# Feed-forward stage with FP4 rounding: two steps that round x take an earlier place in the order of VectorE and GpSimd

## The edit

In GpSimd's order `x_round(r + 2)` stands ahead of `inverse_deviation(r - 2)`, where it stood behind it. In VectorE's order `x_add(r + 2)` stands ahead of `h_scale(r - 1)` and `statistics(r - 2)`, where it stood behind both. No instruction is added, removed or altered.

```diff
         def body(r, par):                      # GpSimd
             if exists(r - 1):
                 h_round(r - 1, 1 - par)
+            if exists(r + 2):
+                x_round(r + 2)
             if exists(r - 2):
                 inverse_deviation(r - 2)
-            if exists(r + 2):
-                x_round(r + 2)
         rounds(pool, body)
...
             if exists(r):                      # VectorE
                 h_measure(r, par, range(0, 1))
+            if exists(r + 2):
+                x_add(r + 2)
             if exists(r - 1):
                 h_scale(r - 1, 1 - par)
             if exists(r - 2):
                 statistics(r - 2)
-            if exists(r + 2):
-                x_add(r + 2)
             if exists(r):
                 h_measure(r, par, range(1, 6))
         rounds(dve, body)
```

## The program it belongs to

```python
def fp4_quant_dequant(x):                     # blocks of 16 along the last dimension
    xb = x.reshape(shape[:-1] + (shape[-1] // BLOCK, BLOCK))
    scale = jnp.maximum(jnp.max(jnp.abs(xb), axis=-1, keepdims=True) / 6.0, 1e-12)
    idx = jnp.searchsorted(_MID, jnp.abs(xb / scale))
    return (_GRID[idx] * jnp.sign(xb) * scale).reshape(shape)

def _L1_ffn_ref(x, w_gate, w_up, w_down):     # x: 32 x 256 tokens of 128; weights 352 x 128, 128 x 352
    gate = fp4_linear(x, w_gate)              # fp4_linear rounds both operands, then multiplies
    y = fp4_linear(x, w_up)
    h = jax.nn.silu(gate) * y
    return fp4_linear(h, w_down)

x = _layernorm(x + _L1_ffn_ref(x, L1_ffn_w_gate, L1_ffn_w_up, L1_ffn_w_down), axis=-1)
```

## Baseline

| what | value |
|---|---|
| median of 3 runs | 2431.27 us (2427.14 to 2432.6) |
| the profiled execution's own time | 2429.41 us |
| its span in the trace | 2427.6 us |
| PE busy (TensorE matmuls) | 2166.0 us, 89% |
| DVE busy (VectorE) | 2013.5 us, 83% |
| ACT busy (ScalarE) | 1856.4 us, 76% |
| POOL busy (GpSimd) | 1504.2 us, 62% |

### Profiler output for the unedited kernel

How to read it: one execution, slowest core, us unless ns; L and a number is a source line. 1 busy time by engine, 2 the same in 40 slices (tenths; PEclk the granted TensorE clock), 3 DMA queues, 4 the chain that set the end, 5 groups by cost and what they waited for, 6 DMA issues and landing times. The chain is left out here.

```text
span 2427.6 us, 62276 instructions
## 1 busy us (share of the span) xinstructions
PE 2166.0 (89%) x23041; PEld 1475.8 (61%) x23041; DVE 2013.5 (83%) x4692; ACT 1856.4 (76%) x5081; POOL 1504.2 (62%) x1153
## 2 busy tenths in 40 slices
PE   6999999999999999988975899999999999667785
PEld 3666666666666666658964566666666666435554
DVE  4777777777777877766777999999999999989995
ACT  4777877777777777764665699999999999635443
POOL 3344433444333465532367799999999999835553
PEclk9999999999999999999997899999999999878887
DMA  3011001111000011122336688888888888500000
GB/s 94 20 24 24 18 21 24 22 24 24 19 22 18 13 26 27 25 89 75 94 93 153 132 190 189 188 189 192 187 192 186 194 183 194 113 1 18 14 18 22
DMA packets 216943, 203.40 MB, mean 84 GB/s; under 512 B 79649, under 2 KB 145730, under 8 KB 216642
## 3 DMA queue, kind: packets, MB, share of 16 engines
q1 hardware_dynamic: 212546, 191.02, 35.1%
q0 software_dynamic: 4096, 8.40, 1.2%
HBM read 167.38 MB, written 31.98 MB: 82 GB/s over the span
## 5 line engine op out<-in xcount | busy, mean ns | idle before, releaser
L1270 POOL TENSOR_TENSOR hs<-hs,c_rep 128x1024 f32<-128x1024 f32 x256 | 601.7, 2374 | 27.2 <-DVE hs L1484 27.0
L1484 DVE TENSOR_TENSOR_SCAN hs<-decay,ps_bx 128x1024 f32<-128x1024 f32 x256 | 576.0, 2271 | 1.6 <-issue 1.6
L518 ACT ACTIVATE probs<-neg_s,neg_max 128x256 f32<-128x256 f32 x1024 | 512.3, 503 | 67.7 <-DVE neg_max L609 67.4
L609 DVE CUSTOM_DVE_ANT_0 neg_s<-clipped,ps_rel 128x256 f32<-128x256 f32 x1024 | 368.9, 416 | 167.9 <-DVE clipped L598 138.2
L1405 ACT ACTIVATE decay<-rep,a_sb 128x255 f32<-128x255 f32 x1024 | 432.0, 500 | 31.1 <-DVE hs L1484 27.1
L526 ACT COPY probsT<-ps_T 128x512 f32<-128x512 f32 x512 | 294.4, 575 | 163.4 <-PE ps_T L771 163.4
L598 DVE TENSOR_SCALAR clipped<-ps_qk 128x1024 f32<-128x1024 f32 x256 | 312.1, 1219 | 88.6 <-PE ps_qk L747 83.8
L1643 PE MATMUL ps_bx<-ident_s,w_bx 128*128 128x128 f32 x2048 | 278.5, 280 | 100.6 <-DVE hs L1484 40.8
L1643 PEld LDWEIGHTS ps_bx<-ident_s,w_bx 128*128 128x128 f32 x2048 | 235.0, 143 | 148.7 <-DVE hs L1484 63.9
L747 PE MATMUL ps_qk<-kT,arena 64*128 64x256 f32 x2048 | 293.2, 405 | 5.5 <-DVE clipped L598 3.5
L758 PE MATMUL ps_rel<-rel_sb,arena 64*32 64x256 f32 x8192 | 281.7, 383 | 6.0 <-POOL arena L422 6.0
(11 more groups left out here) (263 smaller groups left out, 3856.8 us busy)
## 6 DMA issues: line engine op xcount, KB each, us to landing
rep<-d_dram SPq DMA_DIRECT2D x128, 1024.0 KB, 7.8
q_c<-q_dram SPq DMA_DIRECT2D x512, 8.0 KB
d_dram<-delta SPq DMA_DIRECT2D x64, 128.0 KB, 2.7
rows_by_expert<-cum SPq DMA_DIRECT2D x20, 256.0 KB, 2.3
rows<-rows_by_expert SPq DMA_DIRECT2D x20, 256.0 KB
outputs_by_expert<-y_st SPq DMA_DIRECT2D x20, 256.0 KB
arena<-in_moe_packed_w SPq DMA_DIRECT2D x1, 4624.0 KB, 15.0
x_st<-in_attn_x SPq DMA_DIRECT2D x32, 128.0 KB, 2.1
```

The source lines that it names most:

```text
L518: last = nc.scalar.activation(probs[:, u % 2, n], neg_s[:, u % 2, n], ACT.Exp, scale=-1.0, bias=neg_max[:, u % 2, n:n + 1], accum_out=row_ ...
L609: last = nc.vector.tensor_tensor_reduce(out=neg_s[:, u % 2, n], in0=clipped[:, u % 4, hh, c], in1=ps_rel[:, c, hh], scale=-1.0, scalar=3.0 ...
L1270: nc.gpsimd.tensor_tensor(hs[:, g % HB], hs[:, g % HB], c_rep[:, q % 3].unsqueeze(1).to_broadcast([P, CT, L]), ALU.mult).then_inc(prod_ok, 1)
L1484: nc.vector.tensor_tensor_scan(hs[:, g % HB].rearrange("p j t -> p (j t)"), decay[:, g % 4].rearrange("p j t -> p (j t)"), ps_bx[:, g % 2] ...
```

## Forecast, written ahead of the run

VectorE was taken to set the pace of the feed-forward rounds. The freed mask alone counted, 1.10 us in 12 rounds: 2431 - 13 = 2418 us, within 2408 to 2430; filling the idle time counted nothing.

## Measured

Change in run time: -0.67%.

The changed kernel takes 2414.59 us, median of 4 runs (2412.5 to 2417.76), beside 2430.42 us for the kernel before: a ratio of 0.9933, 95% interval 0.9921 to 0.9945. That is 15.8 us less. The profiled execution took 2417.76 us, with a span of 2416.0 us.

What follows compares the result with a forecast made beforehand.

Steps and rivals of the forecast that it cites:

- The main cause: VectorE's exponent mask for h: freed by x's earlier rounding on GpSimd, 1.10 us less in 12 rounds, or 13 us.
- The term that was too small: Idle 0.78 us before h's scaling: x's sum moved there is held, scaling starts 0.6 us later, nothing won or lost.
- The strongest way to the other side: GpSimd's first instruction on x holds h's scaling 1.26 us; with delayed inverse deviations about 2437 us; slower: chance 0.07.
- The slack of ScalarE: ScalarE's constants for h, like the matmuls, have a microsecond or so of slack, so the whole gain reaches the end.

## Review

### Why the prediction was right, and which term was mis-sized

**The main cause.** VectorE sets the pace of the feed-forward rounds (before, it idled for 0.78 us of 16.47 us), and some of its instructions did not run together with GpSimd's: one of the two stood still, and its wait is booked as duration, not as idle time. Before, GpSimd's subtraction for x and VectorE's mask for h (L1765, which takes the exponent bits) began together in each of 12 rounds, and the mask lasted 1.99 us; with the change it lasts 0.89 us, 13.1 us less over the stage, of the 15.8 us by which the kernel became faster. With half the columns in that subtraction and all else as before, the subtraction shrank by 0.54 us, the mask by 0.54 us, and the kernel took 2422.69 us: the mask had waited for that one instruction.

The Trainium skill, in "SBUF — State Buffer", section "SBUF: two separate sides", states that GpSimd and VectorE have a pair of ports in common, which GpSimd and a VectorE instruction in a mode that uses both ports, or with two inputs in SBUF (this only against a GpSimd instruction that reads SBUF), take as an exclusive lock: whichever starts first has it for its whole instruction. The traces agree: the mask was held 1.10 us by a subtraction that began 0.02 us ahead of it, and in the changed kernel the subtraction, 0.15 us behind the scaling of h, lasted 2.59 us instead of 1.26 us. The mask has one input, so by this rule it can only be the mode that holds it; no run here shows the mode itself.

**Both halves of the change are needed.** That x is rounded earlier on GpSimd was taken as the cause of the gain, and it is, but only because its sum comes early too. With GpSimd's order alone the kernel took 2442.57 us, 12 us more than before: x's rounding still waited for the sum behind the statistics and then drew out the product ahead of the mask from 1.63 to 2.48 us, and VectorE waited 0.71 us a round for h's constants. With VectorE's order alone it took 2427.9 us, 2.6 us less, and the mask still lasted 1.99 us. Apart, the two halves add up to 9.4 us more; together they give 15.8 us less.

**The term that was too small.** The idle 0.78 us ahead of the scaling of h was expected to give nothing, because x's sum would be held there until GpSimd's rounding of h ends, with the scaling 0.6 us later. It was held: 1.38 us instead of 0.66 us. But the scaling came only 0.44 us later, 2.84 us after the start of the maximum over h's blocks (L1755) where it was 2.40 us, and x's sum no longer stands behind the statistics: from the start of the scaling to the next step of h (L1757) took 2.75 us instead of 3.34 us. These starts are, before and after:

```profile
2246.75 1.62 DVE L1755 TENSOR_REDUCE w_bx<-w_bx 128x88 f32<-128x1408 f32 x1
...
2252.49 0.25 DVE L1757 SCALAR_TENSOR_TENSOR w_bx<-w_bx,ffn_small 128x88 f32<-128x88 f32 x1
```

```profile
2245.66 1.62 DVE L1755 TENSOR_REDUCE w_bx<-w_bx 128x88 f32<-128x1408 f32 x1
...
2251.25 0.22 DVE L1757 SCALAR_TENSOR_TENSOR w_bx<-w_bx,ffn_small 128x88 f32<-128x88 f32 x1
```

So 0.59 - 0.44 = 0.15 us a round came on top of the mask's 1.10 us. Over 12 rounds that is 12 x 1.25 = 15.0 us, where 13 us had been forecast. The measured gain of 15.8 us has an interval of 13.4 to 19.2 us: it holds 15.0 us, and 13 us lies just below it.

**What could have turned it.** The strongest way to the other side was that GpSimd's first instruction on x holds the scaling of h. The scaling began 0.15 us ahead of it in the round shown, and GpSimd waited. The prediction gave no reason why the scaling should come first, so this much was luck. Nor do the terms given for it reach the 2437 us that it was said to cost: 12 x 0.16 us more than before makes 2433 us, and the rest was put to the inverse deviations without a number. That such a VectorE instruction can be the one that waits is seen in an early round of the changed kernel, where no statistics follow the scaling (VectorE, then GpSimd):

```profile
2172.39 1.61 DVE L2030 SCALAR_TENSOR_TENSOR w_bx<-w_bx 128x1408 f32<-128x1408 f32 x1
2173.93 1.31 DVE L1757 SCALAR_TENSOR_TENSOR w_bx<-w_bx,ffn_small 128x88 f32<-128x88 f32 x1
...
2172.55 2.59 POOL L1857 TENSOR_TENSOR delta<-delta,ex 128x512 f32<-128x512 f32 x1 [0.63 <-DVE delta L1995]
```

L1757 lasts 0.22 us in the later rounds; here it stands until the subtraction ends at 2175.14 us. In the later rounds the statistics lie there, which GpSimd's rounding did not slow. So the order x's sum, scaling, statistics suits both engines: GpSimd waits out the scaling and works beside the statistics. What the scaling would lose if it came second was not measured: a fill put ahead of it, of 128 and then of 512 columns, did not bring that order about (2416.75 and 2423.84 us).

**The slack of ScalarE** was put at a microsecond or so, and it held, but none is left. Constants of h (ScalarE) and the sum that needs them (VectorE), in the changed kernel:

```profile
2256.84 1.48 ACT L1905 ACTIVATE w_bx<-w_bx,ffn_small 128x1408 f32<-128x1408 f32 x1
...
2258.37 1.62 DVE L2000 SCALAR_TENSOR_TENSOR w_bx<-w_bx 128x1408 f32<-128x1408 f32 x1
```

The constants end at 2258.32 us and the sum starts 0.05 us later; before, 1.77 us lay between:

```profile
2241.00 1.47 ACT L1905 ACTIVATE w_bx<-w_bx,ffn_small 128x1408 f32<-128x1408 f32 x1 [0.46 <-DVE w_bx L1765]
...
2244.24 1.62 DVE L2000 SCALAR_TENSOR_TENSOR w_bx<-w_bx 128x1408 f32<-128x1408 f32 x1
```

The inverse deviations are now drawn out by h's product and the mask (the power, L1874, lasts 2.36 us instead of 1.01 us), and ScalarE normalizes behind them. A further cut on VectorE ahead of that sum should meet this wait, which no run here tried.

### What to carry to other kernels

Look for instructions of VectorE and GpSimd that last longer than the same shape does elsewhere in the trace, and see what the other engine began at that moment: a wait booked as duration does not show in the table of waits. Moving work so that GpSimd runs beside reductions or statistics, not beside VectorE's elementwise steps in SBUF, can be worth more than filling an idle gap, and it may take the order of both engines at once: here the statistics lasted 0.88 us beside GpSimd's subtraction and 0.89 us without it, while the mask beside it went from 0.89 to 1.99 us. Work moved into a gap while the other engine still runs may be held there: x's sum took 1.38 us in the gap instead of 0.66 us.

### What the runs showed of the hardware that was not expected

When VectorE's instructions followed each other without a gap, GpSimd stayed out for all of them: with a fill of 0.48 us (a VectorE instruction that writes zeros to 512 columns) added ahead of the scaling of h, the subtraction for x lasted 3.06 us, behind the fill and the scaling of 1.55 us, where it lasted 2.59 us without the fill. The other way round VectorE got in between two GpSimd instructions: in the kernel before, the mask ended 1.99 us after its start, while GpSimd's scaling of x, which starts 0.08 us after the subtraction's end, lasted 1.59 us instead of 1.06 us:

```profile
2256.77 1.59 POOL L1859 TENSOR_TENSOR u<-delta,ffn_small 128x512 f32<-128x512 f32 x1
```

A fill on VectorE, which reads nothing, also kept GpSimd out: with the same fill put behind the statistics, GpSimd's scaling of x lasted 1.56 us instead of 1.06 us. It had begun 0.06 us ahead of the fill, so recorded starts this close together do not tell which engine will wait.

A held instruction grew by a little less than what the other engine's record had left to run: the mask by 1.10 us of 1.24 us, the subtraction in the changed kernel by 1.33 us of 1.46 us, and in an early round of the kernel before h's product by 0.85 us of 0.99 us.
